# A gated cross-attention and mixture-of-experts block: other places for loads, casts and the sigmoid, one more pair in fp32, another order at the end

## The edit

Seven things change place or kind:

- `pb` and the mask load in SyncE's queue, and the up weights' loads no longer wait until ctxT has landed.
- TensorE transposes x before its product for `wq_c`; the context products (`vw_ps`) come before the centring products (`x2h_ps`), with two warming products between.
- The high halves of the up weights' pieces 0 and 1 are cast by VectorE, 2 and 3 by ScalarE behind the exps and the probability copies (before: 0 by VectorE, 1 and 2 by ScalarE ahead of the exps, 3 by a casting DMA). The DMAs for the others are issued behind `sigma`.
- ScalarE does the sigmoid ahead of ReLU 0, and copies `ctxT_v` earlier, `rw_hi` later.
- VectorE copies its half of `pT` ahead of the biases.
- Down pairs 0 and 1 are in full fp32, not 0 alone; the transposes of the routed weights follow up pair 7, not 8.
- At the end the last pair's fp32 product comes before the low products of pairs 14 and 15, and the low product of pair 15 is the one with banks of its own.

```diff
 PER_TILE = PAIR * NTOK // P
-FULL_FIRST = 1
+FULL_FIRST = 2
 FULL_LAST = 1
...
 NSPLIT = SPLIT.stop - SPLIT.start
+LAST_LOW = NPAIR - FULL_LAST - 1
 def cuts(start, stop, step):
...
 AHEAD = 13
-DOWN_ORDER = list(range(NPAIR))
 UP_AFTER = {1: 13, 2: 14, 3: 15, 4: 16}
-ROUTED_WEIGHTS = 8
+ROUTED_WEIGHTS = 7
 SHARED_WEIGHTS = 2
...
 G_LEAD = 3
-WARM = [8, 1, 1, 3, 1]
-UP_HI_CAST = 3
-UP_LO_EARLY = 6
+WARM = [7, 1, 1, 2, 2, 1]
+UP_HI_DVE = (0, 1)
+UP_HI_ACT = (2, 3)
+UP_LO_EARLY = 5
+UP_LO_REST = 6
 NG_T = 5
...
 HI_AHEAD = 2
-LO_DVE = (1, 2, 3, 5, 6, 8, 9, 11, 12, 14, 15)
+LO_DVE = (2, 3, 5, 6, 8, 9, 11, 12, 14, 15)
 DN_DVE = 4
+LOW_LAG = 0
 def slot_before(j):
...
                 eng.wait_ge(l_up[c], 16)
-            if p < UP_HI_CAST:
+            if p in UP_HI_DVE or p in UP_HI_ACT:
                 eng.wait_ge(s_uphi[p], 1)
...
             sp.dma_start(ctxT[:], ctxT_in).then_inc(l_ctx, 16)
-
-            sp.wait_ge(l_ctx, 16)
+            sp.dma_start(pb_s, pb).then_inc(l_pb, 16)
+            sp.dma_start(mask_u8[:], mask).then_inc(l_mask, 16)
             for c, units in enumerate(UP_CHUNKS):
...
             pool.tensor_tensor(rstd1[:], ve[:], neg_half[:], ALU.pow).then_inc(s_rstd1, 1)
-            for p in range(UP_HI_CAST, len(UP_PIECES)):
-                pool.dma_start(up_hi[:, UP_PIECES[p], :], up[:, UP_PIECES[p], :]).then_inc(s_hicast[p], 16)
-
             pool.wait_ge(s_var, 1)
             pool.tensor_tensor(sigma[:], var_s[:], pos_half[:], ALU.pow).then_inc(s_sigma, 1)
+            for p in range(len(UP_PIECES)):
+                if p not in UP_HI_DVE and p not in UP_HI_ACT:
+                    pool.dma_start(up_hi[:, UP_PIECES[p], :], up[:, UP_PIECES[p], :]).then_inc(s_hicast[p], 16)
+
             for p in range(1, UP_LO_EARLY):
...
             pool.tensor_tensor(rstd2[:], v2[:], neg_half[:], ALU.pow).then_inc(s_rstd2, 1)
+            for p in range(UP_LO_EARLY, UP_LO_REST):
+                up_low(pool, p)
             for c in range(len(DN_CHUNKS)):
...
             pool.wait_ge(s_comb, 1)
-            for p in range(UP_LO_EARLY, len(UP_PIECES)):
+            for p in range(UP_LO_REST, len(UP_PIECES)):
                 up_low(pool, p)
...
             act.dma_start(x_s[:], x_tok).then_inc(l_x, 16)
-            act.dma_start(pb_s, pb).then_inc(l_pb, 16)
-            act.dma_start(mask_u8[:], mask).then_inc(l_mask, 16)
             act.preload_act_table_set("exp_and_others")
...
             act.copy(xT[:], xT_ps).then_inc(s_xT, 1)
+            act.wait_ge(l_ctx, 16)
+            act.copy(ctxT_v[:].rearrange("p i b (t k) -> p i b t k", t=2),
+                     ctxT[:].rearrange("p (i t b k) -> p i b t k", i=2, t=2, b=2)).then_inc(s_ctxv, 1)
             act.wait_ge(l_pb, 16)
...
             act.activation(wout_c, par("wout"), ACT.Identity, bias=nmean[:]).then_inc(s_wc, 1)
-            act.wait_ge(l_ctx, 16)
-            act.copy(ctxT_v[:].rearrange("p i b (t k) -> p i b t k", t=2),
-                     ctxT[:].rearrange("p (i t b k) -> p i b t k", i=2, t=2, b=2)).then_inc(s_ctxv, 1)
-            act.copy(rw_hi[:], par("rwT")).then_inc(s_rwhi, 1)
-
             act.wait_ge(s_qTp, 1)
...
             act.activation(m2[:], m2_ps, ACT.Copy, scale=tg[:, 0:1]).then_inc(s_m2, 1)
-            for p in range(1, UP_HI_CAST):
-                up_high(act, act.copy, p)
+            act.copy(rw_hi[:], par("rwT")).then_inc(s_rwhi, 1)
             for i in range(2):
...
                 act.copy(pT[0:SEQ, i, 0, :], pT_ps[i][0:SEQ]).then_inc(s_pT0, 1)
+            for p in UP_HI_ACT:
+                up_high(act, act.copy, p)
             act.wait_ge(s_bias, 1)
...
                 act.activation(act_t[j], act_t[j], ACT.Square).then_inc(s_sq, 1)
-            relu(0)
             act.wait_ge(s_logit, 1)
             act.activation(score[:], logit[:], ACT.Sigmoid).then_inc(s_score, 1)
+            relu(0)
             done = 0
...
             dve.tensor_scalar(var_s[:], qgq, 1.0 / (SEQ - 1), 0.0, ALU.mult, ALU.max).then_inc(s_var, 1)
-            up_high(dve, dve.tensor_copy, 0)
+            for p in UP_HI_DVE:
+                up_high(dve, dve.tensor_copy, p)
             dve.wait_ge(s_sigma, 1)
...
                                   ALU.mult).then_inc(s_pn, 1)
+            for i in range(2):
+                dve.wait_ge(s_pTp, i + 1)
+                dve.tensor_copy(pT[SEQ:P, i, 1, :], pT_ps[i][SEQ:P]).then_inc(s_pT1, 1)
             dve.wait_ge(s_biasp, 2)
...
             dve.tensor_scalar(bias_o[:], bias_o_ps, par("bout"), tg[:, 0:1], ALU.add, ALU.mult).then_inc(s_bias, 1)
+            up_low(dve, 0)
             dve.wait_ge(s_rwhi, 1)
             dve.tensor_tensor(rw_lo[:], par("rwT"), rw_hi[:].bitcast(F32), ALU.subtract).then_inc(s_rwlo, 1)
-            for i in range(2):
-                dve.wait_ge(s_pTp, i + 1)
-                dve.tensor_copy(pT[SEQ:P, i, 1, :], pT_ps[i][SEQ:P]).then_inc(s_pT1, 1)
-            up_low(dve, 0)
             dve.wait_ge(s_bias, 1)
...
             keep_warm(x2c_ps, WARM[0])
+            pe.wait_ge(s_ident, 1)
+            pe.wait_ge(l_x, 16)
+            for t in range(NT):
+                ins = pe.transpose(xT_ps[:, tile(t)], x_s[:, t, :], ident[:])
+            ins.then_inc(s_xTp, 1)
+
             pe.wait_ge(s_cmat, 2)
...
             pe.matmul(wqc_ps, cmat[:, 0:H], par("wq"), start=True, stop=True).then_inc(s_wqcp, 1)
-
-            pe.wait_ge(s_ident, 1)
-            pe.wait_ge(l_x, 16)
-            for t in range(NT):
-                ins = pe.transpose(xT_ps[:, tile(t)], x_s[:, t, :], ident[:])
-            ins.then_inc(s_xTp, 1)
             keep_warm(banks[:, 3, :], WARM[1])
...
             pe.matmul(m2_ps, par("wvT"), wout_both, start=True, stop=True).then_inc(s_m2p, 1)
-            for i in range(2):
-                pe.matmul(x2h_ps[i], cmat[:, 0:H], xT[:, HALF[i]], start=True, stop=False)
-
             pe.wait_ge(s_m2, 1)
...
                 ins.then_inc(s_vwp, 1)
+            keep_warm(x2c_ps, WARM[3])
+            for i in range(2):
+                pe.matmul(x2h_ps[i], cmat[:, 0:H], xT[:, HALF[i]], start=True, stop=False)
             pe.wait_ge(s_z, NT)
...
             pe.matmul(bias_o_ps, par("wout"), par("bv"), start=True, stop=True).then_inc(s_biasp, 1)
-            keep_warm(banks[:, 2, :], WARM[3])
+            keep_warm(banks[:, 2, :], WARM[4])
             for i in range(2):
...
             pe.wait_ge(s_vw, 1)
-            keep_warm(o_ps, WARM[4])
+            keep_warm(o_ps, WARM[5])
             def attention(out, i, cols, start, stop):
...
                     up_low_x(i)
-            def down_product(j):
-                units = range(j * PAIR, (j + 1) * PAIR)
-                if j == NPAIR - 1:
-
-                    pe.wait_ge(l_dnfull, 16 * len(DN_FULL))
-                    pe.wait_ge(s_g[j], PAIR)
-                    for part, cols in enumerate(LAST):
-                        for k, i in enumerate(units):
-                            ins = pe.matmul(last_ps[part], dn_raw[:, i, :], act_t[j][:, k, cols], start=(k == 0),
-                                            stop=(k == PAIR - 1))
-                        ins.then_inc(s_last, 1)
-                    return
-                if j in FULL:
-
-                    pe.wait_ge(l_dnfull, 16 * len(DN_FULL))
-                    for k, i in enumerate(units):
-                        pe.wait_ge(s_g[j], k + 1 if j < HALVES else PAIR)
-                        ins = pe.matmul(o_ps, dn_raw[:, i, :], act_t[j][:, k], start=False, stop=False)
-                    ins.then_inc(s_down, 1)
-                    return
+            def full_product(j):
+                pe.wait_ge(l_dnfull, 16 * len(DN_FULL))
+                for k in range(PAIR):
+                    pe.wait_ge(s_g[j], k + 1 if j < HALVES else PAIR)
+                    ins = pe.matmul(o_ps, dn_raw[:, j * PAIR + k, :], act_t[j][:, k], start=False, stop=False)
+                ins.then_inc(s_down, 1)
+
+            def high_product(j):
                 high_part(pe, j)
-                for i in units:
+                for k in range(PAIR):
+                    i = j * PAIR + k
                     pe.wait_ge(s_dnlo[index_of(i, DN_PIECES)], 1)
-                for k, i in enumerate(units):
                     hi = g_hi[j % NG_T][:, k, :]
...
                     pe.matmul(o_ps, dn_lo[:, i - SPLIT.start, :], hi, start=False, stop=False)
+
+            def low_product(j):
                 low_part(pe, j)
-                for k, i in enumerate(units):
+                for k in range(PAIR):
+                    i = j * PAIR + k
                     ins = pe.matmul(o_ps, dn_hi[:, i - SPLIT.start, :], g_lo[j % NG_T][:, k, :], start=False,
-                                    stop=(i == SPLIT.stop - 1))
+                                    stop=(j == LAST_LOW - 1 and k == PAIR - 1))
                 ins.then_inc(s_down, 1)
+
+            def last_low_product():
+                low_part(pe, LAST_LOW)
```

(30 more changed lines are left out.)

## The computation

```python
def attn(query, key, mask):                     # query: layernorm(x); key = value = ctx; 64 tokens a sequence
    q, k, v = query @ Wq + bq, key @ Wk + bk, key @ Wv + bv          # 8 wide
    s = einsum('bqd,bkd->bqk', q, k) / sqrt(128)
    s = (s - mean(s)) / (std(s, ddof=1) + 1e-8)
    p = softmax(s + where(mask, -1e-32, 0))
    return tile(einsum('bqk,bkd->bqd', p, v), 16) @ Wout + bout

def ffn(x):                                     # x: layernorm of the new x, 128 wide
    c = route(sigmoid(x @ router_w.T))          # top 4 of 8 groups, then top 8 of 64 experts, scaled
    routed = sum(c[:, e:e+1] * (relu(x @ up_w[e])**2 @ down_w[e]) for e in range(64))   # 64 wide each
    return routed + relu(x @ shared_up_w)**2 @ shared_down_w         # 256 wide

x = x + tanh(g_xattn) * attn(layernorm(x), ctx, mask)
x = x + tanh(g_ffn) * ffn(layernorm(x))
```

## The kernel as it stood

| | before |
|---|---|
| median of 3 runs | 83.85 us |
| the profiled execution's own time | 83.8 us |
| its span on the slowest core (8 cores) | 81.7 us (78.7 to 81.7) |
| TensorE busy | 72.5 us (89%) |
| VectorE busy | 61.1 us (75%) |
| ScalarE busy | 43.9 us (54%) |
| GpSimd busy | 42.4 us (52%) |

### Profiler output for the unedited kernel

The page is one execution under the profiler, slowest core; times in us unless marked ns, Lnnn a source line. Parts: engine busy times, 40 slices in busy tenths (PEclk is TensorE's granted clock), DMA queues, the critical chain, the costliest instruction groups (busy, mean ns, idle before and its releaser), DMA issues.

```text
span 81.7 us, 1081 instructions; the slowest of 8 cores (78.7 to 81.7 us)
## 1 busy us (share of the span) xinstructions
PE 72.5 (89%) x334; PEld 54.0 (66%) x334; DVE 61.1 (75%) x138; ACT 43.9 (54%) x60; POOL 42.4 (52%) x55
## 2 busy tenths in 40 slices
PE   6999799916999999999999987999998987988970
PEld 2268478604999788887887556788785754556750
DVE  4550527079512298999999999999999999999370
ACT  0618213191590798999998993756999700000000
POOL 6239536189514032209924961899389299391000
PEclk9999858998589999999999999999999999999999
DMA  0760899999706999995038870662695893990003
GB/s 1 164 212 2 195 225 241 244 303 353 236 9 168 236 334 387 428 416 216 3 116 325 323 267 0 223 215 84 237 359 179 311 381 108 387 353 0 0 0 128
DMA packets 5765, 17.08 MB, mean 209 GB/s; under 512 B 896, under 2 KB 1536, under 8 KB 5760
## 3 DMA queue, kind: packets, MB, share of 16 engines
q0 software_dynamic: 3312, 11.27, 39.3%
q1 hardware_dynamic: 2016, 5.26, 22.5%
q10 hardware_dynamic: 432, 0.49, 1.8%
HBM read 6.93 MB, written 0.26 MB: 88 GB/s over the span
## 4 chain that ended last, share of the span: by engine, by line
PE 27%; DVE 26%; DMA 18%; issue 12%; POOL 8%; POOLq 3%; ACT 3%; SPq 1%; DVEq 0%
DMA up_raw<-in_up 11%; DMA ctxT<-in_ctxT 6%; PE banks L935 5%; PE banks L865 4%; POOL g_lo L449 4%; DVE own L658 4%; POOL g_hi L434 4%; DVE own L656 4%; POOLq L139 3%; DVE dn_lo L367 3%; DVE g_lo L666 3%; PE banks L932 3%; PE banks L931 3%; PE banks L891 2%; PE banks L897 2%
## 5 line engine op out<-in xcount | busy, mean ns | idle before, releaser
L891 PE MATMUL banks<-x_hi,up_hi 128*128 128x512 f32 x34 | 14.2, 417 | 0.0
L355 POOL TENSOR_TENSOR up_lo<-up_raw,up_hi 128x512 fp32r<-128x512 f32 (+1 forms) x7 | 10.2, 1475 | 6.5 <-ACT up_hi L345 2.9
L892 PE MATMUL banks<-x_hi,up_lo 128*128 128x512 f32 x34 | 13.4, 395 | 0.0
L897 PE MATMUL banks<-x_lo,up_hi 128*128 128x512 f32 x34 | 13.4, 398 | 0.0
L935 PE MATMUL banks<-g_lo,dn_hi 128*128 128x512 f32 x30 | 10.1, 416 | 2.9 <-POOL g_lo L449 1.5
L522 ACT ACTIVATE own<-banks 128x1024 f32<-128x1024 f32 x10 | 10.1, 1031 | 4.5 <-PE banks L897 4.4
L931 PE MATMUL banks<-g_hi,dn_hi 128*128 128x512 f32 x30 | 11.9, 396 | 0.0
L932 PE MATMUL banks<-g_hi,dn_lo 128*128 128x512 f32 x30 | 11.9, 395 | 0.0
L526 ACT ACTIVATE own<-own 128x1024 f32<-128x1024 f32 x10 | 10.4, 1058 | 0.0
L658 DVE TENSOR_TENSOR own<-own,banks 128x1024 f32<-128x1024 f32 x8 | 9.7, 1206 | 0.0
L935 PEld LDWEIGHTS banks<-g_lo,dn_hi 128*128 128x128 f32 x30 | 5.2, 188 | 6.3 <-POOL g_lo L449 2.8
(11 more groups left out here) (169 smaller groups left out, 136.5 us busy)
## 6 DMA issues: line engine op xcount, KB each, us to landing
g_hi<-own POOLq DMA_DIRECT2D x8, 512.0 KB, 3.2
g_hi<-up_raw POOLq DMA_DIRECT2D x4, 512.0 KB, 3.7
dn_raw<-in_dn SPq DMA_DIRECT2D x3, 640.0 KB, 7.7
dn_hi<-dn_raw POOLq DMA_DIRECT2D x3, 640.0 KB, 6.7
up_raw<-in_up SPq DMA_DIRECT2D x3, 512.0 KB, 9.2
g_hi<-dn_raw POOLq DMA_DIRECT2D x3, 512.0 KB, 3.3
up_hi<-in_up POOLq DMA_DIRECT2D x4, 256.0 KB, 12.5
up_raw<-in_up SPq DMA_DIRECT2D x1, 640.0 KB, 13.7
```

The source lines that it names most:

```text
L355: eng.tensor_tensor(up_lo[:, UP_PIECES[p], :], up_raw[:, UP_PIECES[p], :], up_hi[:, UP_PIECES[p], :].bitcast(F32), ALU.subtract).then_inc( ...
L891: pe.matmul(h, up_hi[:, i, :], x_hi[:], start=True, stop=False)
L892: pe.matmul(h, up_lo[:, i, :], x_hi[:], start=False, stop=False)
L897: ins = pe.matmul(h, up_hi[:, i, :], x_lo[:], start=False, stop=True)
```

## Timing with the edit

Slower: a run takes 3.4% more time than it did.

The changed kernel is slower: 88.15 us (median of four runs, 86.08 to 89.34) against 83.88 us (four runs, 83.64 to 84.17) for the kernel before beside it. The ratio is 1.0343, with a 95% interval of 1.0271 to 1.0415, so about 2.9 us by the ratio. Two of the four executions, at 89 us, were disturbed; such executions are left out of every ratio here, which is why the median stands higher. The profiled execution took 86.08 us.

The account below looks back on a forecast made before the run. Bounds: a chain of small attention steps up to 19.7 us, then, after the routing, VectorE, gapless from 36.7 to 76 us. Front 1.2 plus routing and second half 1.7 minus end 0.7 gave 2.2 us faster: 81.6 us, range 80.3 to 83.0.

Parts of the forecast that it names:

- TensorE gives part of that back, so I count 1.2 us: Attention front: exps start sooner, but x2c products, biases and two warming products precede the probability transposes, leaving 1.2 us gained.
- the exps' delay of 2.5 us: Attention front: ScalarE's load wait and weight casts held the exps to 16.47 us; without them they could start near 14.
- The sigmoid ahead of ReLU 0: Routing: ReLU 0 (1.03 us) stood ahead of the sigmoid; the swap should bring routing chain and gating 1.0 us forward.
- One subtraction fewer: Second half: a further full fp32 pair saves gapless VectorE 1.13 us; with the sigmoid's 1.0, 1.7 us counted.
- The end's order: End: only 0.47 us of products now follow the 0.75 us o_ps sum, and both final additions wait: 0.7 us lost.
- TensorE's pace as the way to a slower kernel: After the front moves, TensorE, not VectorE, sets the pace and ungated loads delay ctxT or weights: 84.6 us; slower 0.07.
- its own two terms there, 0.5 and 0.7 us: In the slower case: the fp32 pair's 0.5 us on TensorE and the end's 0.7 us are both paid.

## Afterwards

### Why the prediction was wrong

The prediction was 81.6 us, 2.2 us faster, at 87% for faster; the kernel became slower, by a ratio of 1.0343 (1.0271 to 1.0415), about 2.9 us.

**The main cause of the slowdown is the new order of two groups of attention products on TensorE, most of it through the clock.** The change puts the context products, and two warming products, ahead of the centring products of x. On the middle core the probability transposes then begin at 19.0 and not 17.0 us, and x_hi, the high half of the centred x and the first step behind attention, at 20.8 and not 18.8 us. The new order put alone into the kernel before, with its one more warming product, took 85.35 us against 83.67 us (ratio 1.0237, 1.0073 to 1.0402), with the transposes at 18.9 us. The old order put alone into the changed kernel took 84.71 us (ratio 1.0187), with the transposes at 17.0 us; with the order of wq_c and the x transposes put back as well it took 83.56 us, a ratio of 1.0042 (0.9987 to 1.0097) to before.

Counted from start to start, the stretch from the m2 product to the transposes took 7.9 to 9.1 us in the changed kernel. Before, it took 5.4 to 6.9 us on the six cores where TensorE did not wait for the probabilities. Before, the centring products ran while ScalarE was making m2, for which the context products wait; now TensorE waits 0.56 us for m2. That wait costs little, as the centring products, coming later, take about as much less (1.0 to 1.5 us against 1.3 to 1.7). The context products are the large part: 3.4 to 3.7 us on the eight cores, against 1.7 to 2.7 us before. The warming products add 0.3 to 0.7 us. Whether the order would cost as much without the added warming product was not tried.

**The step that failed: "TensorE gives part of that back, so I count 1.2 us" of gain in the front.** The step said that the exps' delay of 2.5 us ends, that later products of TensorE take back part, and that 1.2 us are left. It began from the wrong wait, and it did not count the clock.

- ScalarE's casts held the exps back to 16.47 us on two cores of eight, and by about 1 us on a third; the median core's first exp was at 14.1 us and moved to 13.3 us. The page before shows the slowest core, and the full delay was on that core and one more. On five of the others the transposes already waited for TensorE, so that sooner exps bought nothing and TensorE's own list was the path.
- That list runs into a stretch where the granted clock is at half (1.2 GHz). Before, the stretch ended at 12.3 to 15.0 us on the seven cores with a record of it; in the changed kernel it ended at 14.7 to 17.9 us. It lasted 3.4 or 6.8 us in the three kernels with the centring products first, and 6.8 or 10.2 us in the five with the context products first, on every core with a record. A further 2 us came in before the transposes, where a gain of 1.2 was counted: 3.2 us of miss in one term. The granted clock was on the page as 0.84 for 10 to 20 us, and the prediction does not mention it. Of the clock itself, the Trainium skill's page "TensorE: Matmul & The Clock Gate", section "What's actually happening", says that throttled is the default state and activity releases it. The traces show both levels but not what decides between them: on one core of the changed kernel (core 0) the engine had been at products of 8 columns from 5.9 us when the clock fell at 7.4 us, and four warming products put into a later wait did not prevent the next stretch.

**A second loss, not foreseen: VectorE's small subtractions now stand in front of x_lo, the low half of the centred x.** The low half of the router weights is 0.21 us of work. In its new place, beside GpSimd's run of up-weight subtractions, it took 1.30 us, and x_lo waited behind it: from x_hi to logit 5.7 us, where it is 5.0 us with VectorE's old order put back alone, on every core. The traces show more than the duration: on the core whose lines follow, the VectorE subtraction ran until 22.62 us, and GpSimd's first subtraction, which began ahead of it, until 22.53 us.

```profile
21.00 1.53 POOL L358 TENSOR_TENSOR up_lo<-up_raw,up_hi 128x512 fp32r<-128x512 f32 x1 [5.05 <-ACT up_hi L348]
21.32 1.30 DVE L634 TENSOR_TENSOR rw_lo<-pb_all,rw_hi 128x64 fp32r<-128x64 f32 x1
```

The Trainium skill's page "SBUF — State Buffer", section "SBUF: two separate sides", has a mechanism for it: a VectorE operation with two SBUF inputs and a GpSimd operation that reads SBUF need the same port pair, which is "an **exclusive lock**, not a bandwidth split". The two ends, 0.1 us apart, agree.

A late stretch of half clock of 3.4 us, between 25 and 31 us, came on six of eight cores (before, between 19 and 27 us on four), and a core with it takes 1.5 us longer from x_hi to the end: 62.1 against 60.5 us. With VectorE's old order put back alone it came on three cores of eight. Over all traces it came on 7 of 24 cores with that order and on 27 of 40 with the new one; that the order brings it is likely and not shown. Nor does the time show this second loss: with the old order put back the kernel took 85.92 us, a ratio of 1.0264 (1.0193 to 1.0335), which overlaps the changed kernel's.

**The sigmoid ahead of ReLU 0 was to bring 1.0 us.** From logit to sigmoid it is 0.46 and not 1.40 us, on every core: 0.94 us, as said. On the cores without the late half clock the time from logit to the gating of pair 1 is 12.1 and not 13.0 us. Part of that is owed to the routed transposes, which had moved ahead by one up pair: with these behind pair 8 again it was 12.5 us on such a core, and 14.1 and not 12.7 us on cores with the late half clock.

**One subtraction fewer was to give 1.1 us of VectorE's pace, 1.7 us together with the sigmoid.** It gave 0.2 us on the two cores without the late half clock (29.9 against 30.1 us with the old second half, from the gating of pair 2 to the last), and on the six with it this part took 0.7 us longer (30.8 us). VectorE was full only as long as ScalarE and TensorE kept up with it. The stretches of one of the changed kernel's two slowest cores (core 1), 37 to 49 us and 49 to 59 us (PE, PEld, DVE, ACT, POOL busy with counts, clock, DMA share, GB/s), and its costliest gating group:

```profile
37.00:49.00 12.00, 12.00 (x51) 9.05 (x51) 9.58 (x11) 11.63 (x14) 6.54 (x6) 1.00 0.34 126
49.00:59.00 10.00, 10.00 (x41) 7.46 (x40) 9.45 (x8) 7.02 (x8) 7.36 (x7) 1.00 0.39 143
...
L662 DVE TENSOR_TENSOR own<-own,banks 128x1024 f32<-128x1024 f32 x8 | 9.7, 1212 | 2.0 <-ACT own L529 2.0
```

VectorE is busy 9.58 of 12 us, where it had been busy for all 12, TensorE is full and ScalarE nearly so; the group waited 2.0 us for squares that ScalarE makes from TensorE's late up products. What was taken off VectorE became a wait.

**The end's order was to lose 0.7 us.** It did: from GpSimd's last subtraction to the last addition 6.06 and not 5.35 us, on every core, and back to 5.35 us with the old second half. This term was sized rightly.

The prediction did name TensorE's pace as the way to a slower kernel, at 84.6 us and 7%, but looked for it in the second half and in the loads; its own two terms there, 0.5 and 0.7 us, on 83.85 us give 85.05 us before any load is counted. Second half and end together left the time where it was: with both as before, the changed kernel's lowest time was 85.88 against 86.08 us, and from x_hi to the end it took 61.8 to 62.0 us with the late half clock and 60.5 us without, against 62.1 and 60.5 us.

What stays open: why the early half clock lasts longer with the context products first, and what decides on which cores the late one comes. The placing of wq_c is worth 1.1 us on top, and that is a matter of the slowest core. With only the centring products put back it ended at 82.5 to 82.8 us, and in the trace it had both a late x_hi (20.6 us) and the late half clock; with wq_c put back too it ended at 81.0 to 81.5 us, and in the trace no core had both. Why is not shown.

### What to carry to other kernels

Before moving a product on an in-order TensorE, look at what it covers where it stands: here the centring products filled the wait for m2, and with them behind it the engine waited 0.56 us, the context products took 3.4 to 3.7 instead of 1.7 to 2.7 us at the lower clock, and a short critical transpose came 2 us later. Price products of a stretch by its rows at the clock granted there, and read a delay off several cores before building on it, since the slowest core's page may show a wait that most of the others do not have. A small VectorE subtraction belongs in idle time, not beside GpSimd subtractions and in front of the one step that the rest waits for: here it took 1.30 instead of 0.21 us.

### What the runs showed of the hardware

- In the changed kernel and the runs with its VectorE order, cores with one late stretch of half clock of 3.4 us took 1.3 to 1.7 us longer from x_hi to the end than cores of the same kernel without it, and those with one of 6.9 us about 3 us longer (60.3 to 60.7, 61.8 to 62.3 and 63.4 to 63.9 us). In the kernel before one of 3.4 us that began behind x_hi cost 1.1 us (61.2 against 60.1 us).
- Four bf16 warming products that filled 1.04 us of a 1.1 us wait did not keep the clock up: the late stretch came on six of eight cores with and without them.
- Distances between marks without such a stretch agree on all cores to less than 0.1 us (5.00 us from x_hi to logit on eight cores with VectorE's old order put into the changed kernel, 5.67 to 5.74 us in the changed kernel), so that a part of a kernel can be priced far more finely in the traces than in the times.
- A 64-column VectorE subtraction with both inputs in SBUF took 0.21 to 0.22 us on every core of the kernel with VectorE's old order put back, where no GpSimd subtraction ran beside it, and 1.29 to 1.30 us on every core of the five kernels where it began shortly behind one of GpSimd's.
- In the profile of a core the granted clock can lack its first records: the changed kernel's core 1 has none of the early stretch in its mean of 0.980, though its eight context products took 3.72 us, as on cores with the record.
